# Multi-head edge attention: the sum of gathered rows and edge terms, made in two operations instead of one

## The edit

The operation that wrote an item's keys and values at once becomes two. The keys are summed where both were summed before; the values are summed in the same step after the message multiply, the scan (L895) and the ends (L899). A new signal, keys, releases the multiply of keys and queries (L922); kv is now raised by the values' operation, so ring slots and edge terms are handed back after that one.

```diff
-                    E["message"].wait(dve, added - VALUES)
                     E["prod"].wait(dve, added - KEYS)
                     dve.wait_ge(blocks_ready, block_m1.at(added) + (1 + blocks_base))
-                    V.tensor_tensor(out=key_and_value(added),
-                                    in0=in_ring(block_m1.at(added), 0, 2 * D).rearrange("p j (a c) -> p j a c", a=2),
-                                    in1=term[:, added % EB].unsqueeze(2).to_broadcast([P, J, 2, D]), op=ALU.add)\
-                     .then_inc(E["kv"].sem, 1)
+                    V.tensor_tensor(out=key(added), in0=in_ring(block_m1.at(added), 0, D),
+                                    in1=term[:, added % EB], op=ALU.add).then_inc(E["keys"].sem, 1)
+                    rows_of_values = in_ring(block_m1.at(added), D, 2 * D)
...
                     V.tensor_tensor(out=ends[:, ended % SMALL], in0=prefixT[bank].rearrange("p (j h) -> p j h", j=J),
                                     in1=last.to_broadcast([P, J, H + 1]), op=ALU.mult).then_inc(E["ends"].sem, 1)
+                if has(added, ITEMS):
+                    E["message"].wait(dve, added - VALUES)
+                    V.tensor_tensor(out=value(added), in0=rows_of_values, in1=term[:, added % EB], op=ALU.add)\
+                     .then_inc(E["kv"].sem, 1)
...
                 if has(multiplied, ITEMS):
                     E["query"].wait(dve, multiplied)
-                    E["kv"].wait(dve, multiplied)
+                    E["keys"].wait(dve, multiplied)
```

More of the change, by code:

```diff
@@ L647 @@
                 "onehot", "absent", "weight", "onehot32", "factor", "kept_max",
-                "kv", "message", "scan", "ends", "shown", "peak", "rescaled", "fresh_max", "summed",
+                "keys", "kv", "message", "scan", "ends", "shown", "peak", "rescaled", "fresh_max", "summed",
                 "prod", "drop", "alpha")
@@ L749, in value @@
             return lent[:, KEYS + m % VALUES]
-        def key_and_value(m):
-            a, b = m % KEYS, KEYS + m % VALUES
-            return lent[:, a:b + 1:b - a].rearrange("p s j d -> p j s d")
         def in_ring(at, a, b):
```

## The computation

```python
q = (x @ Wq + bq).reshape(N, heads, C)
k = (x @ Wk + bk).reshape(N, heads, C)
v = (x @ Wv + bv).reshape(N, heads, C)
e = (edge_attr @ We).reshape(E, heads, C)
key_e = k[src] + e
alpha = jnp.sum(q[dst] * key_e, axis=-1) / jnp.sqrt(C)
m = jax.ops.segment_max(alpha, dst, num_segments=N)
p = jnp.exp(alpha - m[dst])
denom = jax.ops.segment_sum(p, dst, num_segments=N)
w = p / (denom[dst] + 1e-16)
msg = (v[src] + e) * w[..., None]
agg = jax.ops.segment_sum(msg, dst, num_segments=N)
```

## Baseline

| | |
|---|---|
| time, median of 3 runs | 7128.57 us (7117.6 to 7134.32) |
| profiled execution | 7134.77 us, span 7133.0 us |
| VectorE, GpSimd, TensorE busy | 4515.9, 4765.7, 5709.2 us of the span |
| multi head: first to last gather starts | 2438.8 to 4766.9 us |
| multi head: first to last sum (L871) starts | 2447.6 to 4781.4 us |
| VectorE idle before L871 | 331.7 us, of it 319.2 us until GpSimd's announcement |

### Profiler output for the unedited kernel

The page is one execution under the profiler, slowest core; times in us unless marked ns, Lnnn a source line. Parts: engine busy times, 40 slices in busy tenths (PEclk is TensorE's granted clock), DMA queues, the critical chain, the costliest instruction groups (busy, mean ns, idle before and its releaser), DMA issues. The chain is left out here.

```text
span 7133.0 us, 172653 instructions
## 1 busy us (share of the span) xinstructions
PE 5709.2 (80%) x39803; PEld 4501.8 (63%) x39803; DVE 4515.9 (63%) x12911; ACT 3367.2 (47%) x8069; POOL 4765.7 (67%) x4738
## 2 busy tenths in 40 slices
PE   3688888889766567777777777776889999999997
PEld 2677777778764366666666666673555555666666
DVE  4344445555567677788889999994444555555554
ACT  2334444445444445555556666662334444444442
POOL 0677777777773277777777777752777777777760
PEclk7787888899887666777778888987999999999999
DMA  2455555666543666666667776756444555555552
GB/s 78 125 142 144 150 150 156 157 165 168 133 92 103 201 183 185 189 188 191 193 195 200 207 207 198 211 156 178 108 110 112 116 118 119 122 123 121 123 117 63
DMA packets 1111078, 1069.51 MB, mean 150 GB/s; under 512 B 399272, under 2 KB 882780, under 8 KB 1110068
## 3 DMA queue, kind: packets, MB, share of 16 engines
q1 hardware_dynamic: 934900, 646.58, 33.2%
q0 software_dynamic: 175168, 411.90, 23.5%
HBM read 892.39 MB, written 165.49 MB: 148 GB/s over the span
## 5 line engine op out<-in xcount | busy, mean ns | idle before, releaser
L792 POOL DMA_INDIRECT ring_multi<-kv_rows,src_cols x1564 | 1767.4, 1130 | 604.7 <-issue 488.1
L1153 POOL DMA_INDIRECT ring_pool<-pool_rows,src_cols x1564 | 1477.9, 945 | 659.6 <-issue 472.9
L1153 POOL DMA_INDIRECT ring_single<-h_rows,src_cols x1564 | 1479.1, 946 | 562.7 <-issue 470.2
L993 PE MATMUL ps_q_multi<-query_multi,onehotT_multi 128*128 128x128 bf16 x5856 | 514.1, 252 | 670.6 <-DVE prod_multi L922 668.5
L993 PEld LDWEIGHTS ps_q_multi<-query_multi,onehotT_multi 128*128 128x128 bf16 x5856 | 432.2, 114 | 762.2 <-issue 757.3
L1316 ACT ACTIVATE row_single<-ring_single 128x512 f32 x488 | 308.3, 632 | 1148.0 <-POOLq L1144 686.2
L1316 ACT ACTIVATE row_pool<-ring_pool 128x520 f32 x488 | 309.1, 633 | 1142.2 <-POOLq L1144 1131.1
L871 DVE TENSOR_TENSOR x_rows<-ring_multi,term_multi 128x1024 f32<-128x1024 f32 x488 | 595.5, 1220 | 331.7 <-POOLq L783 319.2
L1233 DVE CUSTOM_DVE_ANT_0 masked_single<-mask_single,ps_s_single,start_single 128x512 f32<-128x512 bf16 x488 | 364.8, 748 | 499.4 <-PE ps_s_single L1264 451.9
L982 PE MATMUL ps_d_multi<-message_multi,onehot 128*128 128x136 f32 x3904 | 678.9, 329 | 0.1
L982 PEld LDWEIGHTS ps_d_multi<-message_multi,onehot 128*128 128x128 f32 x3904 | 632.5, 238 | 0.8 <-issue 0.2
(11 more groups left out here) (222 smaller groups left out, 12163.9 us busy)
## 6 DMA issues: line engine op xcount, KB each, us to landing
term_multi<-edge_terms SPq DMA_DIRECT2D x488, 256.0 KB
edge_terms<-edge_term SPq DMA_DIRECT2D x391, 256.0 KB
dst_pool<-in_dst_rows SPq DMA_DIRECT2D x488, 128.0 KB
dst_multi<-in_dst_rows SPq DMA_DIRECT2D x488, 128.0 KB
dst_single<-in_dst_rows SPq DMA_DIRECT2D x488, 128.0 KB
query_multi<-query_parts SPq DMA_DIRECT2D x488, 96.0 KB
cols<-query_cols SPq DMA_DIRECT2D x488, 64.0 KB
ring_pool<-pool_rows,src_cols POOLq DMA_INDIRECT x1564
```

The source lines that it names most:

```text
L792: pool.indirect_dma_start(out=ring[:, u, j, :], out_offset=None, in_=g.kv_rows, in_offset=bass.IndirectOffsetOnAxis(ap=g.src_cols[:, c:c + ...
L993: i = T_.matmul(ps_q[n % 2][:, j], onehotT[:, n % TURNED, j], query[:, n % QB, k], start=(k == 0), stop=(k == 2))
L1153: pool.indirect_dma_start(out=ring[:, u, j, :], out_offset=None, in_=rows, in_offset=bass.IndirectOffsetOnAxis(ap=g.src_cols[:, c:c + 1], ...
```

## On the chip

Run time went down by 0.55%.

The changed kernel took 7084.77 us (median of 7 runs, 7058.35 to 7095.88) beside 7123.17 us before (7 runs, 7116.79 to 7135.62): ratio 0.9945, 95% interval 0.9933 to 0.9958, so 30 to 48 us less. The profiled execution spans 7056.6 us. 15.0 us of the lead were there before the multi head began (first gather at 2423.8 us, before at 2438.8 us), in a stage that the change doesn't touch. The head itself, from the first gather's start to the last's, went from 2328.1 to 2263.4 us.

The account below looks back on a forecast made before the run. It took GpSimd's gathers, held up by VectorE, to bound the multi head. With nothing early, 12 us at the end and some 10 us in the middle, it expected about 18 us less: 7111 us, range 7084 to 7140.

Parts of the forecast that it names:

- GpSimd as the limit, held up by VectorE: Multi head: GpSimd's 1564 gathers set the pace; each waits until a running VectorE operation with two SBUF inputs has ended.
- VectorE's own cost: VectorE's step per item: splitting the sum into two operations adds 0.06 us per item.
- Nothing to gain early: Early in the multi head: a block's last gather starts inside the sum and would still wait for the multiply; gain zero.
- 12 us at the end: Last 305 gathers: shorter waits give 21 us, but VectorE's idle 19.0 us less 7 us of added work leaves 12 us.
- 10 us in the middle: Middle of the multi head: the shorter waits should give some 10 us more.
- The way to slower: Each block's gather waits out sum and multiply 0.06 us later, then meets the value sum: 23 us, 7152 us; slower 0.13.

## Review

### Why the kernel became faster, and by more than was predicted

**The main cause.** GpSimd sets the pace of this head: its 1564 indirect gathers and the gaps before them filled the stage. A gather that starts while VectorE runs an operation with two inputs in SBUF is held until that operation, or at times the one right behind it, has ended. The sum of gathered rows and edge terms was the longest such operation, 1.22 us; as two halves of 0.68 us it holds a gather for less. The gathers' busy time fell from 1767.4 us to 1693.2 and 1692.0 us in two traces, and the kernel from 7123.17 to 7084.77 us (ratio 0.9945, interval 0.9933 to 0.9958). That it is the hold, and not that other operations start earlier, is shown by three kernels: with the sum split but both halves left at its old place the time was 7091.3 us, the same as the changed kernel's 7091.51 us on that chip; with the whole sum moved behind scan and ends it was 7143.78 us beside 7141.69 us before; and with the sum left at its place and length but with one SBUF input (it left the edge terms out) it was 6988.55 us, its gathers at 995 instead of 1130 ns. Where the pieces stand decides in which stretch the gain falls: with both halves at the old place the first half of the gathers took 38.6 us less than before and the second 2.4 us more; with the whole sum moved the first took 16 us more and the second 17 us less; in the changed kernel it was 18 to 26 and 30 to 39 us less.

The Trainium skill, "SBUF — State Buffer", section "Who interferes with whom", says that a VectorE instruction with two SBUF inputs contends with a GpSimd instruction that reads SBUF, and that a reduction on this chip never does. The traces agree with both: 0.95 us for a gather that started inside the 1.20 us reduction, and 1.85 us for one that started inside the sum. The same section infers that an addition of two tensors leaves the making of a DMA's descriptors alone; for these gathers the measurement decides: the sum held 447 of the 1564 of the kernel before for 257 us. Whether it was the making of descriptors or the reading of the gather's offsets that waited, no run shows.

**GpSimd as the limit, held up by VectorE: right.** That was the mechanism of the prediction, and it is borne out: once the sum had one SBUF input, 443 gathers started in it and were held 1 us in all.

**VectorE's own cost: right.** 0.06 us more per item was predicted; the median step without idle time went from 4.125 to 4.194 us. It cost little because VectorE had idle time to give: 331.7 us before the sum in the kernel before, 242.0 us in the changed one.

**Nothing to gain early: wrong in its mechanism.** The prediction put the early part at zero: a block's last gather starts inside the sum, since one announcement releases both, and was thought to wait for the message multiply anyway. The one gather it showed was held 0.9 us, through sum and multiply; that was the exception. In the kernel before, 390 gathers were let in at the end of the sum and 57 only behind the multiply, and all 207 gathers held in a sum for which VectorE had just waited, the early case, were among the 390. So the early gather was waiting for the sum alone, and now it is let in at the end of the keys' half, with the multiply right behind. In the first 782 gathers the hold of a block's last gather fell from a mean of 0.41 us to 0.15 us. Part of that was given back one gather later, which now meets the values' half (0.08 to 0.18 us). The time from the first gather to the 783rd went from 1145.9 us to 1119.8 and 1128.2 us: 18 to 26 us less, as much as the whole forecast of about 18 us. The prediction drew no line between early and middle; the first quarter of the gathers alone gained 4 to 10 us, where it had zero.

**12 us at the end: right; 10 us in the middle: too small, and the largest miss.** For the last 305 gathers the prediction took the mean wait of a gather that starts at a random time (0.24 us before, 0.17 us after, 21 us in all) and capped the gain by VectorE's idle time there, 19.0 us less 7 us for its longer steps. The hold in these gathers fell by 27 us (73.9 to 46.7 and 46.5 us), but from the start of the first to that of the last they took 467.9 us before and 456.6 and 454.7 us after: 11 and 13 us less. The cap was real: VectorE's idle time before its last 112 sums fell from 19.0 us to 1.8 and 2.8 us. The middle was put at 10 us without a sum. Between the first quarter of the gathers and the last 305 the gain was 44 and 30 us. There VectorE had more idle time to give: before the sums of the second and third quarter of the items 134.5 us, of which 84.7 and 94.2 us were left.

**The sum.** The prediction's own terms, 12 and 10 us, make 22 us and not the 18 it forecast; where the rest went it doesn't say. The traces of the changed kernel have the head 65 and 47 us shorter than the one trace of before; the medians fell by 38 us, and by 50 us in the later measurement (7141.69 to 7091.51 us).

**The way to slower** that the prediction named supposed that every block's gather waits out sum and multiply and then meets the values' sum as well. The last step happens (0.10 us more per block in the first half); the first does not.

**What stays open.** When such operations stand back to back, what decides whether a waiting gather is let in between them is not shown. In the kernel before, the 57 gathers that waited for the multiply too had all started in a sum that VectorE came to without idle time, but so had many that were let in. With keys' half, values' half and multiply back to back, 243 gathers were held from the keys' half on: 172 were let in behind it, none behind the values' half, 71 behind the multiply. That this kernel took the same time as the changed one, though its gathers were held 254 instead of 215 us, rests on one trace and is not explained.

### What to carry to other kernels

Where GpSimd's gathers set the pace, read their durations against VectorE's operations: if the shortest is much below the mean, look for what VectorE runs as the long ones start, and count its inputs in SBUF. Then shorten the longest such operation or bring one of its inputs from elsewhere than SBUF, even at the price of one more operation, as long as VectorE still has idle time. (A multiply whose second input lay in PSUM held none of the 79 gathers that started in it.) Put other work between the pieces where VectorE has little idle time: late, the pieces back to back held gathers as long as the whole had. Estimate the gain stage by stage from the idle time that each has: the one stretch for which this was done came out right. Reckon that a waiting gather is mostly let in at the end of one operation, and count in the trace how often it isn't; a single row can be the exception.

### What the runs showed of the hardware that was not expected

- The hold is exact: a held gather ended 0.82 or 0.83 us after the operation that held it, in the rows of all five kernels, and an unheld one took 0.94 to 0.96 us.
- Back to back is not the same as one: with the sum split but both halves left at its place, ahead of the multiply, 71 gathers were held 1.64 us through three operations, while 172 were let in between the first two with no gap between them in the trace.
- The changed kernel's executions differ by up to 38 us (7058.35 to 7095.88). In two that lay 33 us apart the gathers had the same length (1693.2 and 1692.0 us in sum); the waits for them to land differed (62.6 and 93.1 us).
